# A fused decoder layer with a mixture-of-experts FFN: one of four shared-expert groups moves behind the routed tiles

## The edit

Only the first three groups (EG = 3) stay ahead of the routed tiles. The fourth group's steps come after them (`last_group`), PE starting with its first `group_up` ahead of the last tile's second `h_T`. SP writes the fourth group's rows to `acc` at the start as they are, without a shared sum; at the very end, after the reload from `acc`, `add_group(3)` adds the shared sum. The other twelve rows are reloaded, their mean and variance taken (in steps 3 to 8) and normalised (in steps 4 to 9) during the last group, and only two of the eight pairs are left for after it. The group sums and the next group's transposed rows now use banks 4 and 5 for even groups and 6 and 7 for odd ones, and `add_group(g - 1)` moves from step 0 to step 6 of group g; PE waits for it in step 7 ahead of `group_T`, no longer in step 1. The 24 weight pieces are spread over three groups, 8 in each (steps 2 to 9 of group 0, steps 0 to 7 of groups 1 and 2).

```diff
...
     gate, up = ps[:, 0:2, :], ps[:, 2:4, :]
-    yp = ps[:, 4:6, :].rearrange("p k (t c) -> p (k t) c", c=E)
+    def pair(g):
+        return 4 + 2 * (g % 2)
+    def sums(g):
+        return ps[:, pair(g):pair(g) + 2, :].rearrange("p k (t c) -> p (k t) c", c=E)
+    def turned_x(g):
+        return ps[:, pair(g):pair(g) + 2, :]
     yr = ps[:, 4, 0:E]
...
     htp = [ps[:, 5 + 2 * k, :].bitcast(F16)[:, 0:(c1 - c0) * 2 * P] for k, (c0, c1) in enumerate(HALVES)]
-    xgp = ps[:, 6:8, :]
     xrp = ps[:, 6, 0:E]
...
     N_CONST = 7
-    HR = STEPS * NG
-    PPG = NE * 3 // NG
+    EG = NG - 1
+    HR = STEPS * EG
+    HL = HR + 2 * TILES
+    PPG = NE * 3 // EG
+    SPREAD_FROM, NORM_FROM = 3, 4
+    ADD_AT, TURN_AT = STEPS - 4, STEPS - 3
...
-            for g in range(NG):
+            sp.dma_start(rows[:, G * EG:, :], x_all[:, G * EG:, :]).then_inc(f_init, 16)
+            for g in range(EG):
                 for s in range(PPG):
...
                 load_tile(n)
-            first_sum(NG - 1)
+            first_sum(EG - 1)
             for n in range(XR, TILES):
...
             group_high(0)
-            for g in range(NG):
+            for g in range(EG):
                 group(g)
+            def last_group():
+                for s in range(STEPS):
+                    tanh(HL + s, s, GT)
+                    hidden_high(HL + s, s, ht_hi[:, s % 2, 0:GT])
+                    if s == 0:
+                        y_out(TILES - 1)
+                    k = s - NORM_FROM
+                    if 0 <= k < LOADS * EG // NG:
+                        norm(k)
...
             routed_tiles(act, unit)
-            y_out(TILES - 1)
-            for k in range(LOADS):
+            last_group()
+            for k in range(LOADS * EG // NG, LOADS):
                 norm(k)
...
                     xa = x_all[:, G * g + 2 * t:G * g + 2 * t + 2, :]
-                    dve.scalar_tensor_tensor(out=xa, in0=ps[:, 4 + t, :].rearrange("p (b c) -> p b c", c=E),
+                    dve.scalar_tensor_tensor(out=xa, in0=ps[:, pair(g) + t, :].rearrange("p (b c) -> p b c", c=E),
                                              scalar=1.0 / WSCALE, in1=xa, op0=ALU.mult, op1=ALU.add
...
                     hidden_low(h, s, ht_lo[:, s % 2, 0:GT], ht_hi[:, s % 2, 0:GT])
-                    if s == 0 and g:
+                    if s == ADD_AT and g:
                         add_group(g - 1)
...
             group(0, extra=routing)
-            for g in range(1, NG):
+            for g in range(1, EG):
                 group(g)
+            def last_group():
+                for s in range(STEPS):
+                    swiglu(HL + s, s, GT)
+                    hidden_low(HL + s, s, ht_lo[:, s % 2, 0:GT], ht_hi[:, s % 2, 0:GT])
+                    k = s - SPREAD_FROM
+                    if 0 <= k < LOADS * EG // NG:
+                        for b in range(BL * k, BL * k + BL):
+                            spread(b)
...
                 else:
-                    add_group(NG - 1)
+                    add_group(EG - 1)
                 for half in range(2):
...
             second_half_in(TILES - 1)
-            for b in range(B):
+            last_group()
+            for k in range(LOADS * EG // NG, LOADS):
+                dve.wait_ge(c_ld[k], 16)
+            add_group(EG)
+            for b in range(G * EG, B):
+                dve.wait_ge(f_gy, 2 * EG + (b - G * EG) // 2 + 1)
                 spread(b)
...
-            def group_down(h, s):
+            def group_down(g, h, s):
                 e, j, p = s // IC, s % IC, s % 2
...
                     for k in range(G // 2):
-                        pe.matmul(ps[:, 4 + k, :].rearrange("p (j n) -> p j n", n=P), nought[:],
+                        pe.matmul(ps[:, pair(g) + k, :].rearrange("p (j n) -> p j n", n=P), nought[:],
                                   nought[:].unsqueeze(1).to_broadcast([P, 512 // P, P]),
...
                     r = slice(t * P, (t + 1) * P)
-                    ins = split_products(yp[:, t, :], [(ht_hi[:, p, r], ht_lo[:, p, r])],
+                    ins = split_products(sums(g)[:, t, :], [(ht_hi[:, p, r], ht_lo[:, p, r])],
                                          [(wsh[:, e, 2, 0, j * E:(j + 1) * E], wsh[:, e, 2, 1, j * E:(j + 1) * E])],
...
                         pe.matmul(total, ones[:], hf, start=True, stop=True).then_inc(f_rank, 1)
-                    if s == 1 and g:
-                        pe.wait_ge(f_gy, 2 * g)
                     if s:
-                        group_down(h - 1, s - 1)
+                        group_down(g, h - 1, s - 1)
                     elif g:
-                        group_down(h - 1, STEPS - 1)
-                    if s == STEPS - 3 and g < NG - 1:
+                        group_down(g - 1, h - 1, STEPS - 1)
+                    if s == TURN_AT:
+                        if g:
+                            pe.wait_ge(f_gy, 2 * g)
                         group_T(g + 1)
...
             pe.wait_ge(f_nought, 1)
-            for g in range(NG):
+            for g in range(EG):
                 group(g, rank_at=None if g else 3)
...
                 if n == 0:
-                    group_down(HR - 1, STEPS - 1)
+                    group_down(EG - 1, HR - 1, STEPS - 1)
                 pe.wait_ge(f_xlo, n + 1)
...
-                    pe.wait_ge(f_gy, 2 * NG)
+                    pe.wait_ge(f_gy, 2 * EG)
                 h_T(n, 0)
                 w_last, w = w, w_next
+            group_up(EG, HL, 0)
             h_T(TILES - 1, 1)
             down(TILES - 1, w_last)
+            for s in range(1, STEPS):
+                group_up(EG, HL + s, s)
+                if s == 1:
+                    pe.wait_ge(f_hTin[1], TILES)
+                group_down(EG, HL + s - 1, s - 1)
+            group_down(EG, HL + STEPS - 1, STEPS - 1)
```

More of the change, by code:

```diff
@@ L1340, in group_high @@
                 for c in range(EC):
-                    act.activation(xg_hi[:, c, :], xgp[:, c, :], ACT.Copy).then_inc(f_ghi, 1)
+                    act.activation(xg_hi[:, c, :], turned_x(g)[:, c, :], ACT.Copy).then_inc(f_ghi, 1)
             def tanh(h, k, n):
@@ L1484, in group_low @@
                     dve.wait_ge(f_ghi, EC * g + c + 1)
-                    dve.tensor_tensor(xg_lo[:, c, :], xgp[:, c, :], xg_hi[:, c, :], ALU.subtract
+                    dve.tensor_tensor(xg_lo[:, c, :], turned_x(g)[:, c, :], xg_hi[:, c, :], ALU.subtract
                                       ).then_inc(f_glo, 1)
@@ L1598, in group_T @@
                     for c in range(EC):
-                        ins = pe.transpose(xgp[:, c, t * P:(t + 1) * P], x_all[:, G * g + t, c * P:(c + 1) * P],
+                        ins = pe.transpose(turned_x(g)[:, c, t * P:(t + 1) * P], x_all[:, G * g + t, c * P:(c + 1) * P],
                                            id32[:])
```

## What the kernel has to compute

```python
logits = einsum('th,eh->te', xt, w_router)            # 8 experts
topk_w, topk_i = top_k(sigmoid(logits), 2); topk_w /= sum(topk_w)
expert_out = (silu(xt @ wg[e].T) * (xt @ wu[e].T)) @ wd[e].T      # 640 hidden units, the chosen two of 8
sgate, sup = silu(xt @ sg[j].T), xt @ su[j].T          # j = 0, 1: two shared experts, for all tokens
out = sum_e comb[t, e] * expert_out[t, e] + sum_j (sgate * sup) @ sd[j].T
x = layernorm(x + out)
```

## Where the time went without the edit

| | |
|---|---|
| device time, median of 3 runs | 905.84 us (904.58 to 906.74) |
| the profiled execution, span of the core | 910.0 us |
| PE busy | 778.1 us (86%) |
| DVE busy | 585.1 us (64%) |
| ACT busy | 512.8 us (56%) |
| POOL busy | 311.8 us (34%) |

### Its profile

The page is one execution under the profiler, slowest core; times in us unless marked ns, Lnnn a source line. Parts: engine busy times, 40 slices in busy tenths (PEclk is TensorE's granted clock), DMA queues, the critical chain, the costliest instruction groups (busy, mean ns, idle before and its releaser), DMA issues.

```text
span 910.0 us, 19793 instructions
## 1 busy us (share of the span) xinstructions
PE 778.1 (86%) x7471; PEld 502.4 (55%) x7471; DVE 585.1 (64%) x1300; ACT 512.8 (56%) x941; POOL 311.8 (34%) x481
## 2 busy tenths in 40 slices
PE   2877999999999999988689688999899999999960
PEld 1434555555555555554345345555588777877750
DVE  3455677777777777755358755868566665666533
ACT  2445577777777777774224433535355555555533
POOL 3134245555555555544200870000022222222224
PEclk9987699999999999997589899999999999999985
DMA  8118000000000000000022680515023222222325
GB/s 231 58 43 243 2 1 2 3 1 2 1 3 1 1 2 3 2 2 1 1 67 90 185 249 33 158 40 163 24 37 48 48 47 48 43 48 47 48 30 184
DMA packets 38281, 50.99 MB, mean 56 GB/s; under 512 B 9264, under 2 KB 33072, under 8 KB 38192
## 3 DMA queue, kind: packets, MB, share of 16 engines
q1 hardware_dynamic: 31040, 40.39, 15.0%
q0 software_dynamic: 7152, 9.34, 6.2%
HBM read 31.04 MB, written 18.68 MB: 55 GB/s over the span
## 4 chain that ended last, share of the span: by engine, by line
PE 33%; DVE 8%; DMA 3%; issue 2%; POOL 2%; ACT 2%; SPq 0%; ACTq 0%; POOLq 0%; DVEq 0%
PE ps L1608 29%; PE ps L1687 2%; DVE th L1495 1%; DVE wr L218 1%; DVE th L1492 1%; POOL xs L1296 1%; PE ps L1667 1%; DVE ht_lo L1500 1%; DMA acc<-y_sb,xin 1%; ACT th L1349 1%; DMA x_row<-acc 1%; DMA wst<-in_wx 1%; DVE x_row L1513 0%; PE ps L1599 0%; DMA xs<-x_row,sl 0%
## 5 line engine op out<-in xcount | busy, mean ns | idle before, releaser
L1310 POOL DMA_INDIRECT acc<-y_sb,xin x39 | 60.5, 1552 | 279.3 <-ACT y_sb L1378 279.3
L1608 PE MATMUL ps<-wr,xr_hi 128*128 x624 | 129.3, 300 | 0.0
L1608 PE MATMUL ps<-xg_hi,wsh 128*128 128x512 f16 x320 | 104.6, 389 | 5.8 <-DVE xg_lo L1485 5.8
L675 DVE TENSOR_REDUCE c_qs<-ps 128x4 f16<-128x512 f32 x128 | 83.5, 693 | 37.8 <-PE ps L933 36.2
L1349 ACT ACTIVATE th<-ps 128x384 f32<-128x384 f32 (+1 forms) x118 | 57.1, 484 | 89.4 <-PE ps L1608 77.5
L675 DVE TENSOR_REDUCE a_qs<-ps 128x4 f16<-128x512 f32 x128 | 85.3, 690 | 23.5 <-PE ps L933 22.5
L508 ACT ACTIVATE a_pt<-ps 128x512 f32<-128x512 f32 x128 | 74.7, 596 | 41.9 <-PE ps L950 39.5
L1608 PE MATMUL ps<-wr,xr_lo 128*128 x312 | 93.5, 300 | 0.0
L1492 DVE SCALAR_TENSOR_TENSOR th<-th,ps 128x384 f32<-128x384 f32 (+1 forms) x118 | 65.0, 551 | 42.3 <-ACT th L1349 34.3
L1354 ACT ACTIVATE hs<-th 128x384 f16<-128x384 f32 x78 | 36.6, 470 | 79.3 <-DVE th L1495 79.3
L508 ACT ACTIVATE c_pt<-ps 128x512 f32<-128x512 f32 x128 | 69.8, 604 | 19.4 <-PE ps L950 19.2
(11 more groups left out here) (209 smaller groups left out, 1754.0 us busy)
## 6 DMA issues: line engine op xcount, KB each, us to landing
wst<-in_wx SPq DMA_DIRECT2D x30, 640.0 KB
xs<-zero SPq DMA_DIRECT2D x1, 5031.0 KB, 23.2
xin<-xs SPq DMA_DIRECT2D x39, 129.0 KB, 2.1
acc<-x_row SPq DMA_DIRECT2D x4, 512.0 KB
x_row<-acc SPq DMA_DIRECT2D x8, 256.0 KB, 5.6
out<-x_row SPq DMA_DIRECT2D x8, 256.0 KB, 2.1
x_row<-in_x SPq DMA_DIRECT2D x1, 1536.0 KB, 10.4
wst<-in_wqkvT SPq DMA_DIRECT2D x1, 768.0 KB, 4.5
```

The lines of the kernel that those rows point to most:

```text
L675: dve.tensor_reduce(t.qs[:].rearrange("p (c i) s -> p c i s", i=NI)[:, c:c + 4, f % 4, USED], score_bank(t, "m", b, f).rearrange("p (j n) ...
L1310: pool.indirect_dma_start(acc, bass.IndirectOffsetOnAxis(ap=row, axis=0), y_sb[:, n % 2, :], None, compute_op=ALU.add).then_inc(f_acc, 16)
L1608: ins = pe.matmul(o, l[x], r[y], start=(first and n == 0), stop=(last and n == m - 1), skip_group_check=not (first and last))
```

## Measured

The edit saved 2.5% of the run time.

The changed kernel takes 882.11 us in the median (880.46 to 885.99, 4 runs) against 906.15 us (904.58 to 906.74) for the kernel before, run beside it: a ratio of 0.9745, 95% interval 0.9715 to 0.9776, so 24.0 us less. A second comparison gave 882.32 us against 904.45 us, ratio 0.9755 (0.9730 to 0.9781), 22.1 us less. The forecast was 25.6 us less and 880.2 us, with a range from 874 to 888.

What follows compares the result with a forecast made beforehand. PE was taken as the bound, except about 13.6 us lost in group 1 and about 30 at the end. Terms -18.3 (front and end) - 7.5 + 0.3 - 1.1 + 1.0 = -25.6 took 905.84 to 880.2 us; range 874 to 888.

Steps and rivals of the forecast that it cites:

- One group less ahead of the tiles, -42.1: At the front, tiles start after group 2 instead of a fourth group, `tile_up(0)` at about 610.5 instead of 652.60: 42.1 saved.
- -1.1 + 1.0 for zeroing and loads: In group 2, the lost wait at the zeroing saves 1.1; with eight pieces two or three steps lose 1.0 to loads.
- The end, +23.3 and 0.5 for slips: After the last tile, the last group and tail end at 933.3 instead of 910.0; 0.5 charged for six steps with rows.
- 3.91: DVE's time in a last-group step: 2.79 to the end of `hidden_low` plus 1.12 for two rows, against a 3.90 step.
- Rival 2: In the last group, the rows don't fit in the steps; 1 us more in each of six, +6: 886. Chance 0.15.
- Group 0, +0.3: In group 0, two more pieces in steps 2 and 3 lie mostly in DVE's idle time, leaving +0.3 on the path.
- Group 1, -7.5: Group 1 loses its pause at the zeroing but pays for loads: 48.9 against 56.68, -7.8, taken as -7.5.
- seven steps run at this rate: 7 x 0.98 = +6.9: In group 1, while POOL scatters, loads in the two-buffer ring hold seven steps at 4.88 instead of 3.90: +6.9.
- L: Time from a piece load's issue to its use; steps can't be shorter than (L + 3.7) / 2; 6.06 in group 1.
- Rival 1: Group 1 gains nothing, with seven loads in a row under the scatters: 887.7 us. Chance 0.17.
- Rival 3: Group 1 gains nearly all, as loads land sooner than 6.06 (L = 4.6, 1.8 in place of 6.9): 875.1. Chance 0.12.
- Rivals 4 and 5: Two-buffer ring bounds groups 0 and 2 too: slower, chance 0.03; late reload leaves the end unshortened: no change, chance 0.02.

Runs made afterwards that it cites:

- experiment 3: Kernel before with only the alternating banks and the sum in step 6; four groups ahead of the tiles, six pieces each: 899.54 us, ratio 0.9932.
- experiment 6: Changed kernel with rows 0 to 11 spread and normed only after the last group's steps: 890.41 us, ratio 0.9827 against the kernel before.
- experiment 7: Changed kernel with `bn_stats` of each of the twelve rows done twice in the last group: 886.15 us, ratio 0.9794 against the kernel before.
- experiment 1: Kernel before run twice more, no edit: 906.87 and 901.45 us, group 1 taking 49.38 and 49.45 us.
- experiment 8: Changed kernel with each routed piece's load bringing only the first half of its columns: 881.58 us, ratio 0.9733 against the kernel before.
- after: The changed kernel as first measured and profiled, against the kernel before: 882.11 us, ratio 0.9745.
- after_again: The changed kernel a second time, no edit: 882.32 us, ratio 0.9755 against the kernel before.
- e4: Changed kernel with rows 0 to 11 finished only after the last group's steps: 890.41 us, ratio 0.9827 against the kernel before.
- e5: Changed kernel with the twelve rows' `bn_stats` done twice in the last group: 886.15 us, ratio 0.9794 against the kernel before.
- e8: Changed kernel whose last down product signals after its first two rows, their sum, statistics and norm going ahead: 881.66 us, beside 882.32 for the changed kernel.
- experiment 9: Changed kernel with the 24 pieces dealt 4, 10 and 10 in place of 8, 8 and 8: 888.50 us, ratio 0.9801 against the kernel before.
- experiment 5: Changed kernel with one pair of banks for the sums, added in step 0 and waited for in step 1: 890.29 us, ratio 0.9812 against the kernel before.
- experiment 4: Kernel before with eight pieces in groups 0 to 2 and none in group 3, nothing else: 905.34 us, ratio 0.9988.
- e3: Changed kernel with one pair of banks for the sums, added in step 0: 890.29 us, ratio 0.9812 against the kernel before.
- e6: Changed kernel with half loads of the routed pieces: 881.58 us, ratio 0.9733 against the kernel before.
- b_again: Kernel before once more, no edit: 906.87 us, group 1 taking 49.38 us.
- b_again2: Kernel before a third time, no edit: 901.45 us, group 1 taking 49.45 us.

## Review

### Why the prediction was right, and where its parts were not

- *One group less ahead of the tiles, -42.1.* Right: -42.0 from group 2's start to the last tile's first `h_T` in the second pair of profiles, which includes group 2's own -1.1 + 1.0 for zeroing and loads. Group 2 takes 42.69 us where about 43 was said, but the +1.0 was wrong as a price of loads: the zeroing gave 1.1 (41.98 us in experiment 3), ACT waits for no load in group 2, and the 0.7 that came back is PE's longer wait ahead of the tiles, 2.22 us in place of 1.51, the same with half loads.
- *The end, +23.3 and 0.5 for slips.* Right to half a microsecond: +23.3 and +23.7 in the two pairs. PE's part from the end of the last tile's down product (827.25) to 866.47 is 39.2 us (39.4 said), the last wait 2.21 (2.3), from there to the end 12.1 (12.0), the last product of the tiles 1.82 (1.8) as its clock no longer falls. The six steps did not slip, so the 0.5 wasn't needed; experiment 6 shows that the rows cost nothing, experiment 7 that at most 0.1 us of slack was left. One reading behind the 3.91 was wrong: the 2.79 from the first multiplication to the end of `hidden_low` was taken from a step with a piece, whose first half fills the time in which ACT makes the high part. The last group has no pieces, and DVE stands there 0.70 us for ACT. The length came out the same (2.79 us, 842.64 to 845.43) by luck, because the half piece ends just when ACT's copy does; DVE's own work is only about 3.2 of the 3.90. Whether one row's work put into that gap would make room is untested. Rival 2 is refuted.
- *Group 0, +0.3.* It was +0.1 and +0.6 in the two pairs. The kernel before alone varied by more, 48.89 to 49.95 us in its three profiles, so the term is neither confirmed nor refuted.
- *Group 1, -7.5: near the right size by luck, as two errors nearly cancel.* It measured -6.0 in the second pair and -13.5 in the first, which has the long execution in it. The step read "Group 1 would take ... 48.9 against 56.68". Both numbers were off. The 56.68 held 7.2 us that one execution alone had; the group's usual time is 49.4 (experiment 1). And it became 43.2 to 43.5, because the term "seven steps run at this rate: 7 x 0.98 = +6.9" was mis-sized: it measured 0.4 to 1.9 (experiment 8), or 1.2 to 2.7 if the five profiles with this group 1 (after, after_again, e4, e5, e8) are set against the 41.95 (43.05 - 1.1) from which the step starts. The cause is L, taken from one load (6.06 us from issue to use) as if all had it. On the chain that ended last the loads of this group stand for 5.88, 4.55 and 4.52 us; ACT fell 2.5 us behind in all, and the group is about 1.2 us longer than the 41.98 of a group 2 that ends with the same wait. That the two steps without a piece gave back the rest is not shown by itself, but experiment 9, which has no such steps, loses 1.6 to 3.1 us in this group. The prediction also named the wait alone as what group 1 had to lose. The wait is about 4.7 of it (4.75 and 4.59 us). The rest is mostly clock: PE's busy time in the group falls from 42.5 and 43.0 us to 41.25 and 41.16, and the granted clock stays at 1.00 (2.4 GHz) where it was 0.97 and 0.93. Experiment 1 shows the clock at half speed for 3.6 us behind the wait. The sum held this all the same, without a word on it, as it starts from group 2's 43.05 us, which are at full clock.
- *Two slips in the working.* "L = 7.3" as the bound at which group 1 gains nothing gives steps of 5.5 and a group of 53.2 us, which still gains 3.5; it takes L = 8.3. And the unnamed waits of ACT were read as loads that shared the queues. They were in one execution only, and no run shows what they waited for.
- *Rival 1 (group 1 gains nothing)* is refuted by experiments 3 and 5: the banks are worth 6.7 and 8 us. *Rival 3 (loads land sooner)* named the mechanism rightly: it happened in full. The time it gave, 875.1, is not reached, because the 56.68 was too high. With the usual 49.4 in its place, the rival's L gives group 1 -5.7 and the kernel 882 us, which is what was measured.
- *Rivals 4 and 5.* With eight pieces the ring does not bound groups 0 and 2 (ACT waits 0.6 us for loads in group 0 and not at all in group 2), and eight pieces alone make nothing slower (experiment 4). The reload was no limit: it was issued at 831.88, and the first rows followed in step 3 without holding it up.
- *The span against the median.* "I take the same difference", 4.2 us, was wrong: the after's profiled execution has a span of 878.5 and a time of 880.8, so the span lies 2.3 below the time. The two misses have different causes. The predicted span, 884.4, was 5.9 too high because of the loads' term: group 1 was put at 49.2 and took 43.2. The median was 1.9 too low because the 7.2 us of the one long execution were counted as gain against medians that don't have them, which the loads' term made up for only in part.
- *The Trainium skill's rule on alternating queues* (DMA: Bandwidth & Descriptors, section Queues, rings and completion order) gave an estimate of 5.8 us for a load under the scatters. After, one load under the scatters stood on the chain for 5.88 us, close to that, but the others for 4.55 and 4.52, no more than the 4.6 of a load without scatters. So as the rate of all loads the estimate was too long; the rule itself wasn't tested.

### What to carry to other kernels

A rate must be taken from a run of several instances, first to last and divided, and not from the one sample whose wait the trace happens to show; and a two-buffer ring seems to cost only what its steps without a load can't absorb, which fits 8, 8 and 8 pieces being nearly free and 4, 10 and 10 costing 6 us. A stage that stands out in one profile should be seen in a second before its excess is counted as gain, above all if the releaser is unnamed. Work moved under other work is free only as far as the engine it shares has room. Here DVE's way through a step, its waits for ACT included, against PE's step told that beforehand to 0.1 us; its durations alone (3.2 of 3.90) would have promised room that is not there in this order of instructions.

### What was unexpected of the hardware

- A wait of PE of 4.1 to 4.8 us costs more than its length: the zeroing behind it took 1.03 or 1.04 us in place of 0.59 in three of the four profiles that had it, the first one of before left out (0.65 in the fourth), and PE's busy time in the group was 1.2 us more and upwards: 42.5 to 43.7 us at a granted clock of 0.93 to 0.97 over the group, against 40.6 to 41.3 at 1.00 in the eight profiles without the wait.
- One execution in three of the kernel before had idle stretches of 3.12 and 4.59 us in group 1 with no releaser that the profile names; none of the twelve other profiles, of either kernel or of an experiment, had them.
- The wait of 2.21 us ahead of the very last down product was followed by that product at full clock in four profiles (after, after_again, e3, e8) and by a fall to half clock, 1.0 us more, in two (e4, e6).
- The start of group 0, before anything that differs in the two kernels' groups, varied between 456.8 and 461.4 us over the profiles. In b_again and b_again2 this makes 4.7 of the 5.5 us between their spans. What sets it is not known.
